# Splitting the first tile's key search, and moving two pieces of work around it

**Profiler page.** One profiled execution on the slowest core, in us unless ns is written; L12 is line 12 of the kernel. 1 busy time (PEld: TensorE's weight loads), 2 busy tenths in 40 slices (PEclk: granted clock), 3 DMA queues, 4 the chain that ended last, 5 costly groups with the idle time before them and its releaser, 6 DMA issues.

```text
span 131.9 us, 3324 instructions; the slowest of 8 cores (131.6 to 132.4 us)
## 1 busy us (share of the span) xinstructions
PE 105.6 (80%) x1102; PEld 87.7 (67%) x1102; DVE 114.0 (86%) x647; ACT 77.5 (59%) x178; POOL 68.3 (52%) x119
## 2 busy tenths in 40 slices
PE   5999997979999999999989997061002999699991
PEld 5988886778988989679977442050002998567990
DVE  1799899999997888982785999999999999999960
ACT  4169524586985958777165343809992022999711
POOL 4316886999899896874191875572007241200000
PEclk9999999999999999999999999965555579999998
DMA  4598999991000000000000000000000000000011
GB/s 114 161 248 251 298 312 303 341 321 52 5 2 0 0 0 7 0 0 0 0 5 0 2 0 0 2 0 0 2 0 0 7 5 5 0 0 0 5 40 40
DMA packets 3472, 8.34 MB, mean 63 GB/s; under 512 B 512, under 2 KB 1024, under 8 KB 3072
## 3 DMA queue, kind: packets, MB, share of 16 engines
q1 hardware_dynamic: 3312, 8.11, 20.6%
q10 hardware_dynamic: 144, 0.03, 0.1%
HBM read 7.88 MB, written 0.26 MB: 62 GB/s over the span
## 4 chain that ended last, share of the span: by engine, by line
PE 47%; DVE 30%; ACT 10%; DMA 4%; POOL 3%; issue 2%; SPq 1%; DVEq 0%; ACTq 0%; POOLq 0%
PE pair_bank L322 7%; PE pair_bank L559 6%; DVE bidx L1195 6%; PE low_bank L383 5%; PE out_bank L370 4%; DMA xT_sb<-xT 4%; DVE X L1262 3%; PE out_bank L371 3%; PE out_bank L589 3%; DVE posu L1210 3%; PE mid_bank L559 3%; DVE best L1188 3%; DVE st L1010 3%; DVE eprod L1229 2%; ACT distance L781 2%
## 5 line engine op out<-in xcount | busy, mean ns | idle before, releaser
L559 PE MATMUL pair_bank<-Yw,X 128*128 128x48 f16 (+2 forms) x256 | 8.6, 198 | 12.2 <-DVE X L1262 12.0
L559 PEld LDWEIGHTS pair_bank<-Yw,X 128*128 128x128 f16 x256 | 8.4, 107 | 12.8 <-DVE X L1262 12.8
L322 PE MATMUL pair_bank<-wc,xT_sb 128*128 128x256 f32 x64 | 16.4, 381 | 0.1
L643 ACT ACTIVATE scaled<-pair_bank,rs 128x256 f32<-128x256 f32 x31 | 12.6, 473 | 6.2 <-PE pair_bank L322 5.4
L844 POOL TENSOR_TENSOR rs<-ve,half_pow 128x4 f32<-128x4 f32 (+2 forms) x12 | 14.5, 1207 | 3.0 <-ACT ve L632 1.9
L1010 DVE BATCH_NORM_STATS2 st<-x_sb 128x6 f32<-128x128 f32 x60 | 13.5, 279 | 0.2
L370 PE MATMUL out_bank<-out_w_sb,gcos 128*128 128x128 f32 x60 | 12.2, 285 | 1.8 <-POOL gcos L895 1.8
L653 ACT ACTIVATE xn<-x_sb,sh,rs 128x128 f32<-128x128 f32 x30 | 12.3, 485 | 2.3 <-POOL sh L848 2.3
L895 POOL TENSOR_TENSOR gcos<-state,table 128x256 f32<-128x256 f32 x16 | 11.4, 728 | 2.5 <-DVE state L1093 1.8
L322 PEld LDWEIGHTS pair_bank<-wc,xT_sb 128*128 128x128 f32 x64 | 11.0, 190 | 1.2 <-ACT wc L674 0.3
L371 PE MATMUL out_bank<-out_w_sb,gsin 128*128 128x128 f32 x60 | 11.6, 275 | 0.0
(11 more groups left out here) (229 smaller groups left out, 283.4 us busy)
## 6 DMA issues: line engine op xcount, KB each, us to landing
x_sb<-x SPq DMA_DIRECT2D x8, 256.0 KB, 8.1
xT_sb<-xT SPq DMA_DIRECT2D x8, 256.0 KB, 8.3
key_sb<-key_w SPq DMA_DIRECT2D x1, 1296.0 KB, 13.6
wq_sb<-query_w SPq DMA_DIRECT2D x1, 1024.0 KB, 15.9
expert_sb<-expert_w SPq DMA_DIRECT2D x1, 1024.0 KB, 17.8
out_dram<-bias SPq DMA_DIRECT2D x2, 128.0 KB, 2.0
out_w_sb<-out_w SPq DMA_DIRECT2D x1, 128.0 KB, 6.8
w_in<-in_w SPq DMA_DIRECT2D x1, 96.0 KB, 2.8
```

The lines of the kernel that those rows point to most:

```text
L322: m = pe.matmul(spec_p[c], xT_sb[:, g, c * P:(c + 1) * P], wc[:, :], start=True, stop=True)
L559: ins = pe.matmul(o[:, 0:w], hot(m, b * TB + t), Yt[:, first:first + w], start=(h == 0), stop=(h == 1))
L643: ins = act.activation(scaled[:, g % 2, c, :], spec_p[c], ACT.Copy, scale=rs[:, g, c:c + 1])
```

**Old kernel.**

| what | value |
|---|---|
| timed runs | 135.29, 142.03, 142.02 us (median 142.02) |
| the profiled execution | 135.12 us, span 132.4 us on its slowest core |
| granted TensorE clock, mean of the span | 0.923 |
| busy, share of the span | VectorE 114.0 us (86%), TensorE 105.6 (80%), ScalarE 77.5 (59%), GpSimd 68.3 (52%) |
| chain that ended last | TensorE 47%, VectorE 30%, ScalarE 10% |

**Computes.**

```python
x = x + spectral_scan(layernorm(x)) @ W_out
xn = layernorm(x)
q = batchnorm(xn @ w_q)                       # over all 8 x 512 tokens
sim = einsum('pbnhd,hkpd->pbnhk', q, keys)    # 2 axes, 8 heads, 32 keys
sx, ix = top_k(sim[0], 8); sy, iy = top_k(sim[1], 8)
all_scores = sx[..., :, None] + sy[..., None, :]          # 64 pairs
scores, pk = top_k(all_scores, 8)
indices = take(ix * 32 + iy, pk)
h = softmax(scores) * gelu(xn . down_embed[indices])
x = x + sum(h * up_embed[indices])
```

**Change tried.** The first tile's key search alternates tops and numbers by block; TensorE issues the second block's similarities right behind the first's, and ScalarE's copies follow that order; two expert blocks are computed early instead of three, with other banks; tile 3 of group 6 is normalised by VectorE instead of ScalarE; two constants are set by VectorE instead of GpSimd.

```diff
--- before.py
+++ after.py
@@ -219,7 +219,7 @@
         first_p = bank[4:8]
         sim_p = None, bank[0], bank[1], bank[2]
         last_p = bank[1]
-        hidden_p = [bank[i] for i in (7, 2, 0, 3, 7, 4, 5, 6)]
+        hidden_p = [bank[i] for i in (7, 2, 3, 7, 4, 5, 6, 3)]
         bias_p = bank[3]
         number_p, wslot_p = (bank[5], bank[6]), (bank[7], bank[4])
         w_p = bank[0:4], (bank[0], bank[1], None, None)
@@ -269,7 +269,7 @@
         GAPS = 2, 6
         ACT_FIRST = 3
         WIDE_N = 48
-        EARLY = 3
+        EARLY = 2
         ACT_ROWS = 3, 3
         ACT_KEYS = 2
 
@@ -378,8 +378,10 @@
                     for c in range(TILES):
                         if g == LAST - 1 and c == HALF:
                             pe.wait_ge(xn2_act, GROUPS)
+                        if g == LAST - 1 and c == TILES - 1:
+                            pe.wait_ge(xn2_dve, 1)
                         if g == LAST and c == HALF:
-                            pe.wait_ge(xn2_dve, 1)
+                            pe.wait_ge(xn2_dve, 2)
                         m = pe.matmul(gram_p[:, 0:P + 1], xn2[:, g % 2, c, 0:D], xn2[:, g % 2, c, :],
                                       start=(g == 0 and c == 0), stop=(g == GROUPS - 1 and c == TILES - 1))
                     m.then_inc(gram_mm, 1)
@@ -518,9 +520,9 @@
                 pe.wait_ge(centred, 1)
                 folded(1)
                 first_similarities(0)
+                first_similarities(1)
                 folded(2)
                 folded(3)
-                first_similarities(1)
                 first_similarities(2)
                 first_similarities(3)
                 for c in range(1, TILES):
@@ -528,7 +530,9 @@
 
                     pe.wait_ge(sim_done, CHUNKS)
                     hidden(EARLY + c - 1)
-                hidden(LO - 2)
+                for l in range(EARLY + TILES - 1, LO - 1):
+                    hidden(l)
+                pe.wait_ge(g_done, EARLY + 1)
                 hidden(LO - 1)
 
                 def slots(m):
@@ -649,7 +653,7 @@
                     after(act, gram_mm, g - 1)
                     if g == 2:
                         act.wait_ge(own_mm, 1)
-                    for c in range(TILES if g < LAST else HALF):
+                    for c in range(TILES if g < LAST - 1 else TILES - 1 if g < LAST else HALF):
                         ins = act.activation(xn2[:, g % 2, c, 0:D], tile(g, c), ACT.Identity,
                                              scale=rs[:, g + TILES, TILES + c:TILES + c + 1], bias=sh[:, g + TILES, c:c + 1])
                         if c == HALF - 1 and g >= LAST - 1:
@@ -729,9 +733,9 @@
                 for k in range(CHUNKS):
                     act.wait_ge(fold_mm, k + 1)
                     act.copy(fold_M[:, k * W:(k + 1) * W], wide_p[k][:, 0:W]).then_inc(fold_done, 1)
-                    if k:
+                    if k % 2:
                         keep_first(k - 1)
-                keep_first(CHUNKS - 1)
+                        keep_first(k)
                 def pair_parts(c):
 
                     act.wait_ge(axis_top, c + 1)
@@ -791,9 +795,8 @@
                                 placed.append((act_rows, sum(len(ROW_BLOCKS[k]) for k in range(m)) + 1 + ROW_BLOCKS[m].index(t)))
 
                 pair_parts(1)
-                experts(LO - 3)
-                experts(LO - 2)
-                experts(LO - 1)
+                for l in range(EARLY + TILES - 2, LO):
+                    experts(l)
 
                 act.activation(warm[:, 0:1], eps_row[:, 0:1], ACT.Exp)
                 exponentials(0)
@@ -827,10 +830,8 @@
                 pool.memset(eps_row[:, :], EPS)
                 pool.memset(ones[:, :], 1.0)
                 pool.memset(xn2[:, :, :, D:D + 1], 1.0).then_inc(pool_consts, 1)
-                pool.memset(low_off[:, :], -MID)
                 for i in range(RS - max(ACT_ROWS), RS):
                     pool.memset(neg_row[:, i:i + 1], -float(RC * i))
-                pool.memset(round_up[:, :], ROUND)
                 pool.memset(two_less[:, :], -2.0)
                 pool.memset(four_less[:, :], -4.0)
                 for j in range(2):
@@ -969,6 +970,8 @@
 
             @block.vector
             def _(dve):
+                dve.memset(low_off[:, :], -MID)
+                dve.memset(round_up[:, :], ROUND)
                 dve.memset(half_off[0:64, :], MID)
                 dve.memset(half_off[64:P, :], MID + LO)
                 dve.memset(quarter[:, :], TWO_PI / 4)
@@ -1131,6 +1134,11 @@
                     dve.tensor_scalar(ve[:, SLOTS - 1, TILES + h * HALF:TILES + (h + 1) * HALF],
                                       mv[:, SLOTS - 1, TILES + h * HALF:TILES + (h + 1) * HALF, 1], EPS, None, ALU.add).then_inc(last_ready, 1)
 
+                dve.wait_ge(rooted, SLOTS - 1)
+                after(dve, gram_mm, LAST - 2)
+                c = TILES - 1
+                dve.tensor_scalar(xn2[:, (LAST - 1) % 2, c, 0:D], tile(LAST - 1, c), mv[:, SLOTS - 2, TILES + c, 0:1], rs[:, SLOTS - 2, TILES + c:TILES + c + 1],
+                                  ALU.subtract, ALU.mult).then_inc(xn2_dve, 1)
                 dve.wait_ge(rooted, SLOTS + 1)
                 after(dve, gram_mm, LAST - 1)
                 for c in range(HALF, TILES):
@@ -1181,9 +1189,7 @@
                 def best_keys(c):
 
                     for j in range(HF):
-                        if c == 0 and j % CHUNK == 0:
-                            dve.wait_ge(sim_done, j // CHUNK + 1)
-                        elif j == 0:
+                        if j == 0:
                             dve.wait_ge(sim_done, CHUNKS + c)
                         ins = dve.max(best[:, c, j // H, j % H, :], sim[:, c, j, :])
                     ins.then_inc(found, 1)
@@ -1194,6 +1200,32 @@
                     for j in range(HF):
                         ins = dve.max_index(bidx[:, c, j // H, j % H, :], best[:, c, j // H, j % H, :], sim[:, c, j, :])
                     ins.then_inc(axis_top, 1)
+
+                def first_axis():
+
+                    def tops(k):
+                        dve.wait_ge(sim_done, k + 1)
+                        for j in range(k * CHUNK, (k + 1) * CHUNK):
+                            ins = dve.max(best[:, 0, j // H, j % H, :], sim[:, 0, j, :])
+                        if k == CHUNKS - 1:
+                            ins.then_inc(found, 1)
+                        else:
+                            return chain.done(ins)
+
+                    def numbers(k):
+                        for j in range(k * CHUNK, (k + 1) * CHUNK):
+                            ins = dve.max_index(bidx[:, 0, j // H, j % H, :], best[:, 0, j // H, j % H, :], sim[:, 0, j, :])
+                        return ins
+
+                    for k in range(CHUNKS - 2):
+                        chain.wait(tops(k))
+                        numbers(k)
+                    third = tops(CHUNKS - 2)
+                    tops(CHUNKS - 1)
+                    chain.wait(third)
+                    numbers(CHUNKS - 2)
+                    dve.wait_ge(found, 1)
+                    numbers(CHUNKS - 1).then_inc(axis_top, 1)
 
                 def best_pairs(c):
 
@@ -1291,10 +1323,11 @@
                     pair_numbers(m, range(PAIR_ENDS[1], NP))
                     inverses(m, sums)
 
-                for c in range(2):
-                    best_keys(c)
-                    key_numbers(c)
-                    best_pairs(c)
+                first_axis()
+                best_pairs(0)
+                best_keys(1)
+                key_numbers(1)
+                best_pairs(1)
                 best_keys(2)
                 expert_numbers(0)
                 key_numbers(2)
```

**Outcome.** New time over old: 0.9864, so faster.

The changed kernel takes 133.59 us in the median of 8 runs, against 135.4 us of the kernel before, also 8 runs. In some executions of either kernel a die ran slower at a lower granted clock (two of the eight before and three of the eight after, at 140.6 us and more), and every ratio and mean span here leaves such executions out. The means of the others are 135.17 and 133.33 us, so 1.84 us are gone; the ratio is 0.9864, 95% interval [0.983, 0.9898].

A forecast was written before the change was run, and what follows sets the result against it. The prediction took one chain of waits to bound the kernel, VectorE almost alone from tile 0's search to 111.5 us. It summed 135.2 - 0.5 (moments) - 1.05 (search) = 133.65 us and predicted 133.6 us, range 132.7 to 135.1.

The forecast's parts named there:

- The search frees 1.05 us: Search of tile 0: indices of blocks 0 and 1 fill VectorE's waits, ending near 75.5 instead of 76.62; 1.05 us counted.
- The moments free 0.5 us: Second moments of groups 6 and 7: the 16 matmuls end near 62.5 instead of 63.06 us; 0.5 us counted.
- Moving the two constants does nothing: Constants set by VectorE instead of GpSimd: not mentioned in the prediction, and given no term in its sum.
- GpSimd's pair sums fit beside the last numbers: Search of tile 0: GpSimd's sums, 0.94 us after the tops, still fit beside the last two index blocks.
- Both gains reach the end: After the search of tile 0: the 0.5 and 1.05 us gains should both carry through to the kernel's end.
- The low clock reaches into TensorE's last stretch and costs 4.0 us: TensorE's last 9.1 us at the low clock, ratio 1.44, add 4.0 us, giving 137.6 us; slower given chance 0.03.
- From there to 111.5 us VectorE holds the chain almost alone: From the end of tile 0's search to 111.5 us: the chain of waits is VectorE almost alone.

**Why the prediction was right, and where its terms were off.**

The forecast was 133.6 us, from 0.5 us at the second moments and 1.05 us at the key search, both carried to the end. Measured: 133.59 us against 135.4 in the medians, ratio 0.9864 [0.983, 0.9898], or 1.84 us between the means of the runs that the ratio takes, where 1.55 was forecast. That the median fell on the forecast to 0.01 us is luck: the gain is made of three terms, two of them mis-sized in opposite directions and one unseen. **The main cause is VectorE's filled waiting time in the search of the first tile**: from its first top to its first pair search took 5.58 us on the mean of the cores and takes 4.35. With that part alone changed, the kernel ran 134.03 us against 135.33 (ratio 0.991 [0.9882, 0.9939]), and the mean span of the cores fell by 1.25 us of the 1.90 that the whole change takes off on the same chip.

- *The search frees 1.05 us.* Right in its mechanism, 1.23 measured. VectorE finds the best values and their numbers for four blocks of similarities; it had stood 1.00 and 0.17 us waiting for ScalarE's copies of blocks 1 and 3; the numbers of blocks 0 and 1, 0.74 us each, now lie there. The prediction allowed 4.55 us for VectorE's work (70.95 to 75.5), 1.12 less than the 5.67 it read in one core, and counted 1.05 of them; the work took 4.35 on the mean of the cores (4.44 in one core by the prediction's own views). The reordering of TensorE and ScalarE carries 0.32 of it: with their old order put back VectorE waited 0.22 us for block 1 again. The Trainium skill, "Perfetto Trace Analysis", Optimization Strategy, advises to find the gaps on the engine that binds, see what blocks it there, and make that start sooner or complete faster. The gaps here were 1.17 us; moving the second block's similarities forward is that advice, and filling the gap with VectorE's own numbers brought the larger part, 0.91 us.
- *The moments free 0.5 us.* 0.38 measured. The step that failed is the end of TensorE's 16 moment matmuls before the change, read as 63.06 from the chain of waits, where the next product starts at 62.90 by the timeline:

```profile
63.06 0.43 PE mid_bank L465 x2
```

The end forecast for after the change, near 62.5, rests on ScalarE's last tile coming 0.40 us sooner, and the gain is that size. Those 16 matmuls took 1.96 us before, 1.78 of work and 0.18 of waiting for ScalarE, so TensorE and ScalarE were nearly level. That is why neither move is worth its own size: with the early block taken away but all of group 6 on ScalarE the gain was 0.00, with one tile of group 6 on VectorE but three early blocks 0.18, with both moves 0.38.
- *Moving the two constants does nothing.* Not said, but the sum of 135.2 - 0.5 - 1.05 us gave it no term. A 0.22 us gap on GpSimd in group 5 is there on every core of the two profiled kernels that set them on GpSimd and on none of the six profiles with them on VectorE, and the scan of group 5 comes 0.25 us sooner after that of group 4 (5.56 instead of 5.81). The constants were not moved alone. This unseen term and the two mis-sized ones add up to 1.86 us where 1.55 was forecast.
- *GpSimd's pair sums fit beside the last numbers.* Right: in the changed kernel the sums run from 73.46 to 74.40, and VectorE goes from the numbers, which end at 74.66, to the pair search at 74.67 without a wait.
- *Both gains reach the end.* Right: from the first pair search to the last copy out it is 53.29 us before and 53.24 after. The added early block's matmul and activation, now behind the search, cost nothing there.
- *The low clock reaches into TensorE's last stretch and costs 4.0 us.* It did not reach there. The granted clock fell to half (1.2 GHz) near 85 us, when TensorE had stood idle for 2.82 us, and was full again from about 106 us, ahead of the last stretch that starts near 119 us. TensorE's row at 85 us and the windows of the changed kernel (core 2; columns of a window: its length, TensorE busy and matmuls, granted clock, DMA share, GB/s):

```profile
85.35 0.91 PE L543 MATMUL low_bank<-ident_h,eprod 128*128 128x128 f16 x7 [2.82 <-DVE eprod L1261]
```

```profile
84.00:88.00 4.00, 2.48 (x21) 0.66 0.01 2
88.00:104.00 16.00, 4.04 (x93) 0.50 0.01 2
104.00:106.00 2.00, 2.00 (x60) 0.56 0.03 8
106.00:108.00 2.00, 2.00 (x86) 1.00 0.00 0
108.00:128.00 20.00, 18.12 (x312) 1.00 0.03 8
```

The price was read a little low too. The 4.87 us that stood for the low clock ran partly at a higher one (0.81 from 106.0 to 107.2 us, kernel before, core 5); the same 128 matmuls took 5.18 us in the changed kernel, all of them at half clock, against 3.38 at full. At that ratio of 1.53 the last 9.1 us would have cost 4.8 us.

- *From there to 111.5 us VectorE holds the chain almost alone.* Right for the core that was read, not for all, and less so after the change. With the gain ahead of it, more of the expert matmuls fall in the half clock, and TensorE has caught up with VectorE. The chain of waits of the changed kernel's core 2:

```profile
100.39 5.18 PE pair_bank L563 x128
105.57 3.34 PE mid_bank L563 x128
108.91 1.19 PE low_bank L543 x20
110.12 0.37 ACT slot L764
```

TensorE holds this stretch on 2 of 8 cores of the kernel before, on 4 of 8 of the changed kernel, and on 6 of 8 in a second profile of it. In that second profile, two of the six took 53.46 us from the first pair search to the last copy where the other cores took about 53.3: some 0.15 us for the low clock on these cores. More time gained ahead may be lost here; no run tried that.

**What to carry to other kernels.**

When an engine takes its input in blocks and waits between them, look for work on the blocks already there that now stands behind the last one; its worth is about the wait that it fills: here 1.48 us of numbers were moved ahead of later blocks into 1.17 us of waiting, and 1.23 us were gained, 0.32 of them by bringing the second block's input forward. Where two engines meet almost level, moving work off one of them gives only the small lead of the other: price the pair, and look inside a group of matmuls for waiting that its row hides, by comparing its length with the same group's in another run (1.96 against 1.78 us here). Before counting on a stretch, look at its chain on every core and not on the slowest alone. Compare stretches by the mean over all cores and from a common event; single cores of one execution reached the moments up to 1 us apart, more than two of the three parts of this change.

**What the runs showed of the hardware.**

**A gap that goes with the instruction count.** GpSimd shows a gap of 0.22 us near 38 us on all 16 cores of the two profiled kernels with 119 GpSimd instructions, and on none of the 48 cores with 117. The two that are missing set constants at the very start, some 37 us earlier. The profile names no releaser. The Trainium skill, "Runtime: NRT & Kernel Launch", Instruction fetch mechanics, says that an engine's instructions are refilled in fixed blocks and that crossing from one to the next is mostly hidden; a gap tied to a position in the stream would fit a crossing that is not hidden, but no run here shows that this is what it is. An instruction packet of the DMA queues starts within 1 us of this place with the gap and without it (39.49 us on core 5 of the kernel before, 39.45 on core 2 of the changed one), so the trace doesn't decide.

**GpSimd and VectorE slow each other, and either can win.** After the third tile's tops, GpSimd's four pair sums run beside VectorE's products of the pair numbers. For an earlier tile the four sums took 0.94 us; here they took between 2.38 and 3.35 us on the cores of one and the same kernel. The first row is of the kernel before, core 7, and the chain of the same core shows VectorE's side; then core 5 in the same two views:

```profile
85.27 3.35 POOL L919 TENSOR_TENSOR cand<-best 128x64 f32<-128x64 f32 x4 [1.08 <-DVE best L1188]
...
85.19 2.01 DVE eprod L1229 x14
```

```profile
86.03 2.66 POOL L919 TENSOR_TENSOR cand<-best 128x64 f32<-128x64 f32 x4 [1.08 <-DVE best L1188]
...
85.95 2.26 DVE eprod L1229 x14
```

Where GpSimd took 3.35 us, TensorE's first expert matmuls, which wait for VectorE's row matrix, started 0.35 us sooner (25.46 us after the first pair search instead of 25.81); at 3.01 us and less they did not. Five of eight cores took 3.35 us in the profile of the changed kernel with the search put back, one in that of the kernel before. From the first pair search to the last copy these two took 53.09 and 53.29 us on the mean of the cores; four cores more at 0.35 us sooner make 0.18 of the 0.20 us between them, and such draws are a part of the scatter of the times. The Trainium skill, "SBUF — State Buffer", Who interferes with whom, says that a VectorE instruction with two SBUF inputs contends with a GpSimd instruction that reads SBUF, and that issue order decides who is blocked. VectorE's products here have two such inputs and GpSimd's sums read SBUF, and the different outcomes on cores of one kernel agree with that; no run took one of the two engines away.
